# Edge order by extreme destinations, node normalisation ahead of the edge tables: a graph and expert layer on one core

## The diff under test

- The list of next destinations goes, from the inputs and from SP's queue. In its place VectorE takes the smallest and the largest destination of each window (16 edge tiles, per partition), and tests them against the window's first destination: none below it, none more than 127 above it. The misses of all partitions are added up by TensorE; the flag is set if there is any.
- SP loads the first group of x, the constants, the other six groups, sources, destinations and epsilon, and the edge weights between the fifth and the sixth store. Each load that someone waits for has a semaphore of its own.
- VectorE takes the statistics of a group ahead of scaling the one before; statistics and moments have two buffers. It scales one tile of each of the first six groups and three of the last.
- The order check and the index tables of the windows come behind the normalisation of all groups, then the edge tables.
- ScalarE's scaling by epsilon waits for epsilon alone; VectorE's wait for the parameters goes from ahead of the loop into `first_terms`, at step 12; the copy of the first own terms moves from step 4 to 6.

```diff
-SHARED = 4
+SHARED = (1, 1, 1, 1, 1, 1, 3)
@@ sync
             load_x(0)
+            sp.dma_start(const[:, :], consts).then_inc(s_const, 16)
+            for g in range(1, NG):
+                load_x(g)
+            sp.dma_start(src_sb[:, :], src_cols).then_inc(s_src, 16)
             sp.dma_start(dst_sb, dst_cols).then_inc(s_dst, 16)
-            sp.dma_start(next_dst, next_dst_cols).then_inc(s_dst, 16)
-            sp.dma_start(const[:, :], consts).then_inc(s_const, 16)
-            load_x(1)
-            sp.dma_start(src_sb[:, :], src_cols).then_inc(s_edges, 16)
-            sp.dma_start(wgt_sb[:, :], weight_cols).then_inc(s_edges, 16)
-            for g in range(2, NG):
-                load_x(g)
-            sp.dma_start(eps_col, epsilon.to_broadcast([P, 1])).then_inc(s_param, 16)
+            sp.dma_start(eps_col, epsilon.to_broadcast([P, 1])).then_inc(s_eps, 16)
             for g in range(NG):
-                sp.wait_ge(s_xn, g + 1 if g < NG - 1 else NG + 1)
+                if g == NG - 2:
+                    sp.dma_start(wgt_sb[:, :], weight_cols).then_inc(s_weights, 16)
+                sp.wait_ge(s_xn, g + 1)
+                sp.wait_ge(s_xn_too, g + 1)
                 sp.dma_start(tile_rows(x_scratch, g * GROUP, GROUP), group_view(g)).then_inc(s_xn_stored[g], 16)
@@ scalar
-                for t in range(g * GROUP, (g + 1) * GROUP - (SHARED if g == NG - 1 else 0)):
+                for t in range(g * GROUP, (g + 1) * GROUP - SHARED[g]):
...
-            act.wait_ge(s_param, 16 * PARAMS)
+            act.wait_ge(s_eps, 16)
             for g in range(NG):
                 act.wait_ge(s_xn_stored[g], 16)
@@ gpsimd
+            pool.wait_ge(s_src, 16)
             for g in range(NG):
                 pool.wait_ge(s_xn_stored[g], 16)
-            pool.wait_ge(s_edges, 32)
             pool.wait_ge(s_order, 1)
@@ tensor
-            pe.wait_ge(s_falls, 1)
-            nc.tensor.matmul(node[1][:, 0:1], ones, fall_count[:, :], start=True, stop=True).then_inc(s_fall_count, 1)
+            pe.wait_ge(s_misfits, 1)
+            nc.tensor.matmul(node[1][:, 0:1], ones, misfits[:, :], start=True, stop=True).then_inc(s_all_misfits, 1)
@@ vector, scale_and_shift
+                dve.wait_ge(s_scaling, g + 1)
+                for t in range((g + 1) * GROUP - SHARED[g], (g + 1) * GROUP):
+                    view = xn[:, t * D:(t + 1) * D]
+                    ins = dve.tensor_scalar(view, view, rstd[:, t:t + 1], shift[:, t:t + 1], ALU.mult, ALU.add)
+                ins.then_inc(s_xn_too, 1)
@@ vector
             norm_group(0)
+            for g in range(1, NG):
+                norm_group(g)
+                scale_and_shift(g - 1)
             dve.wait_ge(s_const, 16)
-            dve.wait_ge(s_dst, 32)
+            dve.wait_ge(s_dst, 16)
             dve.tensor_copy(first_f[0:1, :], dst_sb[0:1, 0::WINDOW]).then_inc(s_dstf, 1)
-            chain(dve.tensor_tensor(falls, dst_sb, next_dst, ALU.is_gt))
-            dve.tensor_reduce(fall_count[:, :], falls, AX_X, ALU.add).then_inc(s_falls, 1)
-            scale_and_shift(0)
-            norm_group(1)
-            scale_and_shift(1)
-            norm_group(2)
-            scale_and_shift(2)
+            scale_and_shift(NG - 1)
+            whole = (W - 1) * WINDOW
+            for k, op in enumerate((ALU.min, ALU.max)):
+                part = extremes[:, k * W:(k + 1) * W]
+                dve.tensor_reduce(part[:, 0:W - 1], dst_sb[:, 0:whole].rearrange("p (w n) -> p w n", n=WINDOW), AX_X, op)
+                ins = dve.tensor_reduce(part[:, W - 1:W], dst_sb[:, whole:ET], AX_X, op)
+            chain(ins)
             dve.wait_ge(s_first, 1)
...
+            dve.tensor_tensor(ok[:, 2 * W:3 * W], extremes[:, 0:W], first_f[:, :], ALU.is_ge)
+            chain(dve.scalar_tensor_tensor(out=ok[:, 3 * W:4 * W], in0=extremes[:, W:2 * W], scalar=-float(P - 1), in1=first_f[:, :], op0=ALU.add, op1=ALU.is_le))
+            chain(dve.tensor_reduce(misfits[:, :], ok[:, :], AX_X, ALU.add))
+            dve.tensor_scalar(misfits[:, :], misfits[:, :], -1.0, 4.0 * W, ALU.mult, ALU.add).then_inc(s_misfits, 1)
+            dve.wait_ge(s_all_misfits, 1)
+            chain(dve.tensor_scalar(flag[:, :], node[1][:, 0:1], 0.5, None, ALU.is_lt))
             dve.tensor_scalar(unordered[:, :], flag[:, :], -1.0, 1.0, ALU.mult, ALU.add).then_inc(s_order, 1)
...
-            for g in range(3, NG):
-                norm_group(g)
-                scale_and_shift(g)
-            dve.wait_ge(s_scaling, NG)
-            for t in range(NT - SHARED, NT):
-...
-            dve.wait_ge(s_edges, 32)
+            dve.wait_ge(s_weights, 16)
             dve.wait_ge(s_order, 1)
@@ vector, first_terms
-                yield 4
+                yield 6
                 dve.wait_ge(s_own, 2)
-                dve.wait_ge(s_zero, 1)
-                dve.tensor_copy(pad[:, D:D + 1], token_no[:, NT:NT + 1])
                 dve.tensor_copy(agg[:, D:AGG * D], xn[:, 0:(AGG - 1) * D])
                 chain(dve.tensor_copy(agg[:, 0:D], xn[:, (AGG - 1) * D:AGG * D]))
+                yield 12
+                dve.wait_ge(s_param, 16 * PARAMS)
+                dve.wait_ge(s_zero, 1)
+                chain(dve.tensor_copy(pad[:, D:D + 1], token_no[:, NT:NT + 1]))
                 dve.sem_inc(s_ring, 1)
@@ vector, ahead of the loop
-            dve.wait_ge(s_param, 16 * PARAMS)
```

More of the change, by code:

```diff
@@ L123, in __init__, with gnn_moe @@
                     after += TAIL_EVERY
-def gnn_moe(nc, x, src_cols, dst_cols, next_dst_cols, weight_cols, epsilon,
+def gnn_moe(nc, x, src_cols, dst_cols, weight_cols, epsilon,
             w1t, w2t, gnn_rows, g1t, beta1t, wr, br, ln_gt, ln_bt, expert_w1, expert_w2,
@@ L194, in gnn_moe @@
         views = []
-        for width in (GROUP * 6, GROUP * 2, NT, NT, W, W, 3 * W, W, W):
+        for width in (2 * GROUP * 6, 2 * GROUP * 2, NT, NT, W, W, 4 * W, W, W, 2 * W):
             views.append(early[:, at:at + width])
             at += width
-        stats, moments, rstd, shift, first_f, at_f, ok, first_i, at_i = views
+        stats, moments, rstd, shift, first_f, at_f, ok, first_i, at_i, extremes = views
+        assert at <= 2 * FF
         first_i, at_i = first_i.bitcast(I32), at_i.bitcast(I32)
-        fall_count, flag = sb("fall_count", [P, 1]), sb("flag", [P, 1])
+        misfits, flag = sb("misfits", [P, 1]), sb("flag", [P, 1])
         unordered = sb("unordered", [P, 1], I32)
@@ L317, in _ @@
                       (up_bias_col, expert_b1t), (token_no[:, :], token_cols))
[L318 removed]
+            assert len(params) == PARAMS
             for dst, src in params:
@@ L786, in norm_group @@
             def norm_group(g):
+                u, m = (g % 2) * 6 * GROUP, (g % 2) * 2 * GROUP
                 dve.wait_ge(s_x[g], 16)
@@ L794, in norm_group @@
                 ins.then_inc(s_sqrt_in, 1)
             def scale_and_shift(g):
-                of_group = slice(g * GROUP, (g + 1) * GROUP)
+                of_group, m = slice(g * GROUP, (g + 1) * GROUP), (g % 2) * 2 * GROUP
                 dve.wait_ge(s_sqrt, g + 1)
                 chain(dve.reciprocal(rstd[:, of_group], rstd[:, of_group]))
-                dve.scalar_tensor_tensor(out=shift[:, of_group], in0=moments[:, 0::2], scalar=-1.0, in1=rstd[:, of_group],
+                dve.scalar_tensor_tensor(out=shift[:, of_group], in0=moments[:, m:m + 2 * GROUP:2], scalar=-1.0, in1=rstd[:, of_group],
@@ L818, in _ @@
             dve.tensor_tensor(ok[:, W:2 * W], first_f[:, :], high, ALU.is_le)
-            dve.scalar_tensor_tensor(out=ok[:, 2 * W:3 * W - 1], in0=first_f[:, 0:W - 1], scalar=float(P - 1), in1=first_f[:, 1:W], op0=ALU.add, op1=ALU.is_ge)
-            chain(dve.memset(ok[:, 3 * W - 1:3 * W], 1.0))
-            chain(dve.tensor_reduce(flag[:, :], ok[:, :], AX_X, ALU.add))
-            dve.wait_ge(s_fall_count, 1)
-            chain(dve.tensor_tensor(flag[:, :], flag[:, :], node[1][:, 0:1], ALU.subtract))
-            chain(dve.tensor_scalar(flag[:, :], flag[:, :], 3.0 * W - 0.5, None, ALU.is_gt))
+            dve.tensor_tensor(ok[:, 2 * W:3 * W], extremes[:, 0:W], first_f[:, :], ALU.is_ge)
[4 more added lines that the diff above has]
+            chain(dve.tensor_scalar(flag[:, :], node[1][:, 0:1], 0.5, None, ALU.is_lt))
             dve.tensor_scalar(unordered[:, :], flag[:, :], -1.0, 1.0, ALU.mult, ALU.add).then_inc(s_order, 1)
@@ L1130, in _ @@
                 dve.wait_ge(s_list, NQ)
-PARAMS = 12
+PARAMS = 11
 def kernel(**inputs):
```

29 lines of the change are left out of this document (12 added, 17 removed).

## The computation

```python
x = x + gnn(layernorm(x), edge_weight, epsilon, ..., src, dst)      # (6250, 256), float32
x = x + ffn(layernorm(x)[None], Wr, br, ln_g, ln_b, W1, b1, W2, b2)[0]

def gnn(v, ...):
    agg = segment_sum(v[src] * edge_weight[:, None], dst, num_segments=6250)   # dst is sorted
    h = agg + epsilon * v
    h = relu(layer_norm(h @ w1.T + b1, g1, beta1))       # 256 -> 512
    return relu(layer_norm(h @ w2.T + b2, g2, beta2))    # 512 -> 256

def ffn(x, ...):                                         # 8 experts, the best 2 of each token
    weights, top_idx = top2(softmax(x @ Wr + br))
    xe = layer_norm(x) * ln_g[e] + ln_b[e]
    y[e] = gelu(xe @ W1[e] + b1[e]) @ W2[e] + b2[e]      # 256 -> 1024 -> 256
    return weighted sum of the two chosen y
```

## The kernel as it stood

| | us |
|---|---|
| median of 3 runs (lowest, highest) | 2448.35 (2444.83, 2450.25) |
| the profiled execution | 2442.78 |
| its span, first to last instruction | 2441.0 |

### Its profile

The page is one execution under the profiler, slowest core; times in us unless marked ns, Lnnn a source line. Parts: engine busy times, 40 slices in busy tenths (PEclk is TensorE's granted clock), DMA queues, the critical chain, the costliest instruction groups (busy, mean ns, idle before and its releaser), DMA issues. The chain is left out here.

```text
span 2441.0 us, 40943 instructions
## 1 busy us (share of the span) xinstructions
PE 2030.8 (83%) x9940; PEld 1613.6 (66%) x9940; DVE 1296.8 (53%) x4835; ACT 647.9 (27%) x1576; POOL 1712.6 (70%) x1728
## 2 busy tenths in 40 slices
PE   0777878788888889888889888888888988888897
PEld 0344445477767777676677677777776777776786
DVE  6355454566466456555566556556454566455411
ACT  4101002123223223222123223323323332223442
POOL 0777777777777777777777777777777777776122
PEclk9687777889999989999989989999899999989999
DMA  9954545556766766766666766776766666766473
GB/s 313 306 168 132 156 141 173 172 172 204 219 191 191 210 201 193 218 190 201 180 180 202 215 200 192 230 204 193 227 182 205 202 204 187 212 196 205 134 217 95
DMA packets 225483, 476.87 MB, mean 195 GB/s; under 512 B 42336, under 2 KB 140256, under 8 KB 219488
## 3 DMA queue, kind: packets, MB, share of 16 engines
q0 software_dynamic: 92592, 225.96, 34.8%
q1 hardware_dynamic: 132656, 248.23, 31.0%
HBM read 426.62 MB, written 95.33 MB: 214 GB/s over the span
## 5 line engine op out<-in xcount | busy, mean ns | idle before, releaser
L563 POOL DMA_INDIRECT gathered<-normed_nodes,src_sb x1612 | 1539.6, 955 | 544.2 <-issue 503.7
L632 PE MATMUL window<-gathered,select 128*128 128x256 f32 x3224 | 999.3, 428 | 275.7 <-DMA gathered<-normed_nodes,src_sb 246.8
L875 DVE TENSOR_SCALAR select<-const,rel_sb,wgt_sb 128x128 f32<-128x128 f32 x1612 | 546.2, 364 | 867.1 <-PE window L632 824.4
L632 PEld LDWEIGHTS window<-gathered,select 128*128 128x128 f32 x3224 | 611.5, 209 | 526.3 <-issue 296.8
L728 PEld LDWEIGHTS up<-xt,w_now 128*128 128x128 f32 x3296 | 414.8, 201 | 54.2 <-ACT xt L504 45.1
L728 PE MATMUL up<-xt,w_now 128*128 128x128 f32 x3296 | 426.7, 287 | 24.0 <-ACT xt L504 23.7
L739 PE MATMUL down_bank<-w_all,hid_t 128*128 x1648 | 401.3, 388 | 11.2 <-ACT hid_t L515 6.3
L739 PEld LDWEIGHTS down_bank<-w_all,hid_t 128*128 128x128 f32 x1648 | 314.4, 195 | 69.2 <-issue 29.1
L515 ACT ACTIVATE hid_t<-up,small 128x128 f32<-128x128 f32 x824 | 234.1, 369 | 303.5 <-PE up L728 286.5
L588 POOL DMA_INDIRECT out<-y_sb,goes_to x103 | 164.7, 1599 | 156.5 <-DVE y_sb L1117 128.1
L504 ACT ACTIVATE xt<-xt_bank,small 128x128 f32<-128x128 f32 x206 | 83.2, 454 | 426.7 <-issue 253.7
(11 more groups left out here) (164 smaller groups left out, 1352.9 us busy)
## 6 DMA issues: line engine op xcount, KB each, us to landing
w_now<-expert_w SPq DMA_DIRECT2D x103, 1024.0 KB, 6.7
expert_queues<-sorted_rows SPq DMA_DIRECT2D x360, 130.0 KB
gathered<-normed_nodes,src_sb POOLq DMA_INDIRECT x1612
x_in<-expert_queues SPq DMA_DIRECT2D x103, 130.0 KB, 4.8
bias<-expert_b SPq DMA_DIRECT2D x103, 128.0 KB, 5.2
sorted_rows<-rows SPq DMA_DIRECT2D x45, 260.0 KB
w_all<-expert_w SPq DMA_DIRECT2D x8, 1024.0 KB, 17.5
w_all<-x SPq DMA_DIRECT2D x7, 896.0 KB, 11.8
```

Of the source, the lines that this page charges most:

```text
L563: pool.indirect_dma_start(gathered[:, n % RING, :], None, x_scratch, bass.IndirectOffsetOnAxis(ap=src_sb[:, n:n + 1], axis=0)).then_inc(s_ ...
L632: nc.tensor.matmul(window[i % 2][:, 0:D], select[:, n % SELS, :], gathered[:, n % RING, :], start=(n % WINDOW == 0), stop=(n + 1 == edge_s ...
L875: dve.tensor_scalar(select[:, n % SELS, :], iota, rel_sb[:, n:n + 1], wgt_sb[:, n:n + 1], ALU.is_equal, ALU.mult).then_inc(s_select, 1)
```

## On the chip

Change in run time: -0.17%.

| | us |
|---|---|
| changed kernel, median of 20 runs (lowest, highest) | 2442.98 (2438.13, 2446.3) |
| kernel before, 20 runs beside it | 2447.28 (2442.85, 2451.36) |
| ratio, 95% interval | 0.9983 (0.9976 to 0.999) |
| profiled execution of the changed kernel | 2445.46, span 2443.7 |

What follows compares the result with a forecast made beforehand. GpSimd's own pace from the first gather, released by the last store's landing, was taken as the bound: -2.0 -4.1 +0.5 +0.4 = -5.2, so 2448.35 to 2443.1 us; range 2441.8 to 2444.4, widened to 2438.5 to 2448.0.

Steps and rivals of the forecast that it cites:

- What bounds the kernel: GpSimd's gather loop: it runs at its own pace, so a first gather d us earlier ends the kernel d earlier.
- The list, -2.0: SP's DMA queue ahead of the last store: one table less to load, 2.0 us gained.
- The lulls, -4.1: Stores of normalised rows: rows ready sooner keep the queue full to the last store, 4.1 us gained.
- The weights are now put between the fifth and the sixth store, still ahead of the last: no gain, no loss: SP's DMA queue: order doesn't move the end of a full queue, so the weights' new place costs 0.
- The last store's own +0.5: Last store's landing behind the sixth, with parameter loads close behind it: up to 1.1 us later, half of it taken.
- The held gather, +0.4: First gather beside VectorE's edge-table passes: held until behind the last pass, 0.4 us lost, from 0 to 1.1.
- Rival (a): First gather: VectorE's three passes and seven selections shut GpSimd out, +2.3 us, gain 3.3, 2445.0; chance 0.13.
- The order check: VectorE behind the normalisation: reductions 1.83 us each, flag at 44.2, before the last store lands, at no cost.
- rival (b): Order check: reductions priced by the group bring the flag at 55.2, first gather about 56.5, 2450.4 us; chance 0.06.
- Rival (c): DMA queue: lulls have another cause than late rows and stay, only the table's 2.0 us won, 2446.3; chance 0.06.
- rival (d): Own terms' stores beside the first gathers stall GpSimd a few us, gain 1 to 3, 2446; chance 0.05.
- The cover: First gathers beside the own terms' stores: GpSimd waits for a matmul 12 gathers back, some 7 us slack, no cost.

Runs made afterwards that it cites:

- experiment 5: Changed kernel with 24 small memsets on GpSimd, one waiting for the other, ahead of the first gather: 2451.03 us, ratio 1.001.
- experiment 4: Kernel before without the load of the list of next destinations, VectorE comparing the destinations with themselves: 2446.65 us, ratio 0.9996.
- experiment 2: Changed kernel with the edge weights loaded behind the seventh, last store: 2441.22 us, ratio 0.9978.
- experiment 7: Changed kernel with weights loaded last, integer passes in VectorE's wait before the last reciprocal, weights' pass and own-term copies on ScalarE: 2436.2 us, ratio 0.9954.
- experiment 10: Kernel of experiment 7 with the small parameters' loads held until the last store has landed: 2442.4 us, ratio 0.997.
- experiment 11: Kernel of experiment 7 run again without edits, beside the changed kernel on one chip: 2438.36 us, ratio 0.9965.
- experiment 9: Changed kernel with the small parameters' loads held until the last store has landed: 2445.51 us, ratio 0.9984.
- experiment 1: Changed kernel with the edge weights loaded behind the destinations, among the loads, instead of between two stores: 2442.5 us, ratio 0.9981.
- experiment 6: Changed kernel with SP's stores of the own terms held back until 16 edge tiles are added: 2442.64 us, ratio 0.9976.

## Review

### Why the prediction was right and where it was wrong

**What bounds the kernel: right.** GpSimd's pace sets the end (longest wait 0.3; experiment 5), and the first gather follows the last landing by 1.9 to 2.2 us wherever both were read. An earlier start comes out at the end only within the scatter: the last gather is 1.8 to 4.0 us earlier in the three traces, where the prediction named some 5 as a sign, and the medians differ by 4.3.

**The list, -2.0: right in kind, a little large.** Put back, it costs 1.1 to 1.9 against the three starts of the changed kernel (49.46 to 50.19); taken from the kernel before, it gave 1.87, though there by freeing the constants, which the prediction didn't see: the last three stores of experiment 4 still land only 4.0 to 5.5 us behind their issue, so the queue wasn't what held them.

**The lulls, -4.1: right.** The queue is full to the end (1.05 to 1.08); the period of a group is 3.72 us (ScalarE's scalings start at 13.72, 17.44 and so on to 36.04), forecast 3.8; the last scaling on ScalarE ends at 38.1, forecast 38.4. No run takes back the new order of the normalisation by itself, so the size of this term is read from the landings and not tested alone.

**"The weights are now put between the fifth and the sixth store, still ahead of the last: no gain, no loss": this step failed.** The prediction took it that order doesn't move the end of a full queue. Here the slot took 2.8 to 3.5 us in three traces, not 2.0. Moved among the loads, the same bytes gave 0.75 to 1.5; moved behind the last store (experiments 2, 7, 10, 11: 46.17 to 46.51), 3.0 to 4.0 instead of the 2.0 of a table. Against the mean start of the three traces, 49.93, these are 1.2 on one side and 3.6 - 2.0 = 1.6 on the other. So the place costs some 1.2 to 1.6 us, and the last store came at 47.5 to 48.2 for a forecast of 46.4 to 47.5, the first gather at 49.46 to 50.19 for one of 48.4 to 49.5. With the middle, 1.4, the sum is -2.0 - 4.1 + 1.4 = -4.7; the last store measured -4.3 to -5.0.

**The last store's own +0.5: not there.** It lands 1.9 to 2.3 behind the sixth in the three traces, and 2.3 without the parameters behind it (experiment 9: 45.0 and 47.3). Only experiment 1 shows 2.9 (43.8 and 46.7), which no run explains.

**The held gather, +0.4: right in kind, in size partly luck.** The forecast's case is a gather that starts ahead of the last pass and ends 0.1 behind it. Experiment 1 has that case: the first gather ends at 50.00, 0.12 behind the pass that ends at 49.88, and loses 0.15. In the trace of 49.46 it starts inside the pass, ends 1.01 behind it and loses 1.53 - 1.14 = 0.39; in the other two it starts as the last pass ends and takes 1.14, where a longer record was to be a sign of being right. The later landing took away the collision that the forecast start would have had. Rival (a) needed the selections to hold as well, and they don't.

**The order check: right.** Reductions 1.81 for a forecast 1.83, flag at 43.6 for 44.2 (the terms given add up to 44.4); rival (b) is out. Rival (c) is out with the lulls, rival (d) with experiment 6. The cover held: in all three traces no wait of GpSimd exceeds 0.3.

**The chances** stood at 0.48 and 0.48 for faster and same by 0.2%; the result, 0.17%, lies beside that line, as the text said it would.

### What to carry to other kernels

A transfer that must stand ahead of the one that is waited for isn't free to stand anywhere: cost its slot at its new place, and ask first whether it can go behind. Find the engine that never waits, and price an edit ahead of it by when it starts, not by the span of one trace: the tail alone moved by 5 us between executions here. And look at what runs on VectorE in the first microseconds after GpSimd starts; wide passes belong into VectorE's idle time before that, or on ScalarE.

### What was not expected

- With one load between the stores, one DMA engine of 16 finishes last: 20 to 31 GB/s for 1.6 us where 16 engines move 385. Single packets of that load stand for up to 1.25 us; why those, no run settles.
- A gather that starts inside a wide VectorE copy ends 0.81 us behind it, one that starts ahead of it 0.11 to 0.13.
- The gathers of one kernel reproduce to 0.1% or better in the loop (2187.5 to 2189.0 us from first to last in three traces), but 0.7 us in their start and 5.6 us in the tail behind them.
- ScalarE over 1792 columns (1.67 us) leaves GpSimd's gathers at 0.95; VectorE's copy of the same width stretched one to 1.74.
